# Where the two products of a rotation are summed: moved from GpSimd to VectorE

**Trace summary.** One profiled execution on the slowest core, in us unless ns is written; L12 is line 12 of the kernel. 1 busy time (PEld: TensorE's weight loads), 2 busy tenths in 40 slices (PEclk: granted clock), 3 DMA queues, 4 the chain that ended last, 5 costly groups with the idle time before them and its releaser, 6 DMA issues.

```text
span 3031.7 us, 40129 instructions; the slowest of 8 cores (3011.9 to 3031.7 us)
## 1 busy us (share of the span) xinstructions
PE 2896.6 (96%) x15600; PEld 1384.4 (46%) x15600; DVE 841.3 (28%) x1577; ACT 588.5 (19%) x859; POOL 275.1 (9%) x290
## 2 busy tenths in 40 slices
PE   3888999999998999999999999999999999999999
PEld 1444545545554444444444444444444444444444
DVE  3777545555553000111111111111111112111111
ACT  2665323333332111100000000000000000000000
POOL 0111322222222000000000000000000000000000
PEclk9999999999999999999999999999999999999999
DMA  7311630500123444322222222122212276555553
GB/s 156 88 60 61 105 59 20 99 20 11 35 75 54 125 109 114 65 52 57 61 61 50 59 51 42 31 39 42 42 30 41 74 183 133 122 121 122 121 121 99
DMA packets 75304, 228.16 MB, mean 75 GB/s; under 512 B 8432, under 2 KB 27504, under 8 KB 59888
## 3 DMA queue, kind: packets, MB, share of 16 engines
q0 software_dynamic: 14544, 102.83, 19.7%
q1 hardware_dynamic: 60576, 122.77, 13.6%
HBM read 277.54 MB, written 50.86 MB: 108 GB/s over the span
## 4 chain that ended last, share of the span: by engine, by line
PE 69%; ACT 8%; DVE 8%; issue 7%; DMA 4%; POOL 3%; DVEq 1%; ACTq 0%; POOLq 0%; SPq 0%
PE pb L544 40%; PE pb L570 18%; PE pb L489 7%; PE pb L364 2%; POOL t1q L248 2%; DMA rope<-rope 2%; DMA xb<-x 2%; ACT qkT L799 1%; PE pb L555 1%; DVE t1q L635 1%; DVE bnst L579 1%; POOL S_f L242 1%; ACT exk L839 1%; ACT t1k L840 1%; ACT xnT L783 1%
## 5 line engine op out<-in xcount | busy, mean ns | idle before, releaser
L544 PE MATMUL pb<-xnT,wgu 128*128 128x512 bf16 x5632 | 1215.7, 379 | 0.9 <-ACT sst L852 0.9
L544 PEld LDWEIGHTS pb<-xnT,wgu 128*128 128x128 bf16 x5632 | 551.0, 98 | 665.7 <-issue 1.4
L364 PE MATMUL pb<-wsl,xnT 128*128 128x512 bf16 x3072 | 704.3, 383 | 0.0
L364 PEld LDWEIGHTS pb<-wsl,xnT 128*128 128x128 bf16 x3072 | 294.9, 99 | 324.9 <-issue 13.1
L859 ACT ACTIVATE gs<-pb,sg_sb 128x512 f32<-128x512 f32 x176 | 120.9, 687 | 1087.2 <-PE pb L544 1075.4
L570 PE MATMUL pb<-gub,wdb 128*128 128x512 bf16 x1288 | 287.1, 379 | 0.0
L570 PE MATMUL pb<-gul,wdb 128*128 128x512 bf16 x1176 | 265.4, 381 | 6.9 <-DVE wdb L743 6.9
L761 DVE SCALAR_TENSOR_TENSOR gub<-pb,su_sb,gs 128x512 bf16<-128x512 f32 x92 | 69.1, 751 | 541.4 <-PE pb L544 541.4
L570 PEld LDWEIGHTS pb<-gub,wdb 128*128 128x128 bf16 x1288 | 126.0, 98 | 152.0
L761 DVE SCALAR_TENSOR_TENSOR stag<-pb,su_sb,gs 128x512 bf16<-128x512 f32 x84 | 62.9, 750 | 473.3 <-PE pb L544 473.1
L489 PE MATMUL pb<-yto,wob 128*128 128x512 bf16 x768 | 177.9, 382 | 7.7 <-DMA wob<-wo 7.7
(11 more groups left out here) (98 smaller groups left out, 1894.8 us busy)
## 6 DMA issues: line engine op xcount, KB each, us to landing
wgu<-wgu POOLq DMA_DIRECT2D x44, 1024.0 KB, 8.3
wdb<-wd POOLq DMA_DIRECT2D x16, 1408.0 KB, 11.4
xb<-x SPq DMA_DIRECT2D x16, 1024.0 KB, 6.1
s_sp<-sst SPq DMA_DIRECT2D x16, 1024.0 KB, 7.6
ein_s<-s_sp SPq DMA_DIRECT2D x64, 256.0 KB, 3.7
ein_x<-xT SPq DMA_DIRECT2D x64, 256.0 KB, 5.3
yT<-eg SPq DMA_DIRECT2D x64, 256.0 KB, 5.9
gu_sp<-stag SPq DMA_DIRECT2D x84, 128.0 KB, 2.2
```

The lines of the kernel that those rows point to most:

```text
L364: mm = e.matmul(pb[i][:], xcols(k, c), wsl[slot][:, k * 512:(k + 1) * 512], start=(k == 0), stop=(k == KT - 1))
L544: mm = e.matmul(pb[b][:], wgu[ht % 2][:, a:a + 128], xnT[:, k * L + tb * 512:k * L + (tb + 1) * 512], start=(k == 0), stop=(k == KT - 1))
```

**Old kernel.**

| what | value |
|---|---|
| median of three runs | 3034.0 us |
| the profiled execution's own time | 3033.28 us |
| its span on the slowest core (core 4) | 3031.7 us |
| TensorE matmul, busy in the span | 2896.6 us, 96% |
| VectorE | 841.3 us, 28% |
| ScalarE | 588.5 us, 19% |
| GpSimd | 275.1 us, 9% |
| GpSimd sums of the rotation, q and k | 81.1 and 81.2 us, 64 instructions each, 1267 and 1268 ns of one |
| the window from 250 to 300 us: TensorE, VectorE, GpSimd busy | 40.48, 38.95 and 9.12 us of 50 |
| the window from 400 to 600 us: TensorE, VectorE, GpSimd busy | 191.94, 104.14 and 57.38 us of 200 |

**Reference program.**

```python
xn = _layernorm(x, axis=-1)
...
q = _apply_rope(split(xn @ Wq), cos, sin)      # the same for k; v = split(xn @ Wv)
# _apply_rope: concatenate([xe * c - xo * s, xe * s + xo * c], axis=-1)
beta = jnp.clip(jax.nn.sigmoid(xn @ Wg + bg), 0.8, 0.9995)
phi_q, phi_k = elu(q) + 1.0, elu(k) + 1.0
def step(S, z):                                # once for each of the 2048 tokens
    S = S * b_t[..., None, None] + pk_t[..., :, None] * v_t[..., None, :]
    z = z * b_t[..., None] + pk_t
    y_t = einsum('bhd,bhde->bhe', pq_t, S) / (sum(pq_t * z) + EPS)
s = y @ Wo + bo
...
g = silu(ffn(xn))                              # gate, up, down: 2048 x 5632, weights int - 128
return x + s * g
```

**Modification.** VectorE adds the two products itself, right behind the instructions that write them, after a wait for its own last write. The two sums leave GpSimd's loop, and with them GpSimd's two waits for VectorE in each unit; what is left in that loop is the decay of the state and the issue of the weight loads. The functions, the tiles and the semaphores that the other engines wait for stay as they are.

```diff
@@ GpSimd, loop over w
                         e.wait_ge(s_add, n_state(u))
                         e.tensor_tensor(s3, s3, aC[:, a0:a0 + HG][:, :, None].broadcast_to([128, HG, 129]),
                                         ALU.mult).then_inc(s_mul, 1)
-                    if w < NU:
-                        e.wait_ge(k_rot, w + 1)
-                        e.tensor_tensor(t1k[:], t1k[:], t2k[:], ALU.add).then_inc(k_add, 1)
-                        e.wait_ge(q_rot, w + 1)
-                        e.tensor_tensor(t1q[:], t1q[:], t2q[:], ALU.add).then_inc(q_add, 1)
@@ VectorE
-                def rotate(u, b, t1, t2, rot, mm, fin):
+                def rotate(u, b, t1, t2, rot, add, mm, fin):
...
                     e.tensor_tensor(halves(t2)[:, :, 1, :], p4[:, :, 0, :],
                                     sn[:, None, :].broadcast_to([128, HG, 64]), ALU.mult).then_inc(rot, 1)
+                    e.wait_ge(rot, u + 1)
+                    e.tensor_tensor(t1[:], t1[:], t2[:], ALU.add).then_inc(add, 1)
...
-                        rotate(w, 0, t1k, t2k, k_rot, k_mm, k_fin)
+                        rotate(w, 0, t1k, t2k, k_rot, k_add, k_mm, k_fin)
...
-                        rotate(w, 1, t1q, t2q, q_rot, q_mm, q_fin)
+                        rotate(w, 1, t1q, t2q, q_rot, q_add, q_mm, q_fin)
```

**Effect.** Run time went down by 0.77%.

The changed kernel takes 3007.48 us (median of four runs, 3007.2 to 3013.35) where the kernel before takes 3033.54 us: a ratio of 0.9923, with a 95% interval from 0.9904 to 0.9943, so about 0.8% faster. The profiled execution after took 3007.2 us; its slowest core, core 2, spans 3005.7 us where core 4 of before spanned 3031.7 us, 26.0 us less. The cores lie closer together too: 2999.2 to 3005.7 us instead of 3011.9 to 3031.7 us.

A forecast was written before the change was run, and what follows sets the result against it. It took a VectorE, ScalarE and TensorE chain to set group 0's units and nearly full TensorE to limit later groups; 3 us won against 2 to 4 lost summed to about zero: 3032 us, between 3020 and 3046.

The forecast's parts named there:

- In the three later groups TensorE is busy 193.74 of 200 us and VectorE has half its time free, so little can be won there: Groups 1 to 3: TensorE nearly full, VectorE half free, so moving the sums was expected to win little.
- k's earlier sum, about 0.6 us, and q's added 0.8 us leave the mask 0.2 us later, hidden behind the projection of v: Later groups' units: k's sum 0.6 us earlier, q's adding 0.8, mask 0.2 later, with the projection of v hiding it.
- GpSimd no longer waits for VectorE before it issues the next group's k weights: Start of the kernel: these weights leave near 6 us instead of 89.92 and meet the load of x.
- The loss of 2 to 4 us at the start: Start: early k weights meet the load of x, for which VectorE already waited 9.97 us; estimated loss 2 to 4 us.
- the forecast's rival: Start: early weights hold back x by their whole transfer, some 13 us, never caught up, about 3046 us; no separate chance.
- The 3 us to be won in group 0: First group: q's sum costs about 0.8 us, VectorE's cast returns 1.0; some 0.2 us won in each of 15 units.
- The range: Whole kernel: between 3020 and 3046 us, with chance 0.95 for a time within 2%.

**Why the prediction of no change was wrong.**

The forecast was 3032 us, between 3020 and 3046, that is no change; the kernel took 3007.48 us. The main cause of the gain is that GpSimd was freed from waiting for the rotations, and it paid twice, where the forecast saw nothing: its weight loads left earlier, and its sums left a round of work that was longer than TensorE's own. Issuing the weights of groups 2 and 3 one unit earlier, with nothing else changed, gave 16 us (ratio 0.9946, interval 0.9928 to 0.9964); the sums on VectorE with all loads about as late as before gave 12 us (0.9962, 0.9949 to 0.9975). Against them stand some 6 us lost at the start. 16 + 12 - 6 = 22 us, and the change as a whole gave 0.77% of 3031 us, 23 us.

**"In the three later groups TensorE is busy 193.74 of 200 us and VectorE has half its time free, so little can be won there" was the step that failed first.** A busy share of 97% was taken for a bound, and what it left idle was put at nothing: 6.26 of 200 us is, as an estimate, 19 us over the 600 us of groups 1 to 3, and most of it in that window was one late table of cosines and sines. Nor was TensorE the bound between the late tables. The unit took 12.53 us and TensorE's work needs 12.23: with both sums left on GpSimd and only the loads of groups 2 and 3 issued a unit earlier, TensorE was busy 198.03 of 200 us and the units still took 12.53 us. What set them was a round without a wait for TensorE anywhere: the addition to the state on VectorE, its decay on GpSimd, ScalarE's copies and exponentials of k, final k and the rotation of q on VectorE, GpSimd's sum of q, ScalarE's exponential of q, then final q, output and the next addition to the state on VectorE. On core 4 this goes from one decay at 709.59 us to the next at 722.18, 12.6 us. VectorE's part in it was in the trace: before, VectorE went into the product of k with no idle time, and after, it waits 1.33 us for the projection of k. From the end of q's last product to the exponential it took 1.51 us through GpSimd and takes 0.89 us through VectorE; 0.3 us of that was enough to make TensorE the bound. TensorE's own short waits pointed to the wrong place: with the one ahead of the transposition of y taken away the time did not move (ratio 1.0012).

**"k's earlier sum, about 0.6 us, and q's added 0.8 us leave the mask 0.2 us later, hidden behind the projection of v" was right in its two pieces and in the hiding, not in the balance.** From final k to the mask (VectorE's masking of the scores) it takes 2.67 us instead of 1.87, 0.8 more, and with k's sum on VectorE beside q's the exponential of k starts 0.6 us sooner (2.24 instead of 2.86 us after the product of k). But ScalarE's own turn came sooner too, and from the product of k to the mask it takes 6.30 us instead of 6.61, so the mask comes 0.3 us sooner. These two pieces are why both sums must move. With q's sum alone on VectorE the unit was 12.51 us, because the later mask held up TensorE's recurrence by 0.28 us; with k's sum alone it was 12.53 us, because q's path was as before and GpSimd's sum of k, ready at 712.12 us, had not delayed ScalarE, which came to it at 712.71; with both it is 12.23.

**"GpSimd no longer waits for VectorE before it issues the next group's k weights" was seen, but followed only to the first load.** The same wait stood before the loads of groups 2 and 3. Before, they left 8.0 us after unit 32's first product of k (562.49 against 554.45 us on core 4); after, at about the same moment as that product. The last of these six loads of 1024 KB lands 46 us after the first is issued (608.1 against 562.49 us). Into this time fall, from SyncE's queue, a store of y of 1024 KB, issued 18.7 us after unit 32's first product of k before and 18.0 after, and behind it the rope table (the cosines and sines) of unit 36: the store took 35.2 us to land and the table 23.4 us before, 29.2 and 17.9 after, and each time the table landed 0.2 us behind the store. It came 5.23 us late before and in time after. The Trainium skill says in "DMA: Bandwidth & Descriptors", section "Queues, rings and completion order", that a DMA engine takes turns between the queues that have work, and takes the descriptors of one queue in the order of its ring. The trace agrees as to the order in one queue: 585.16 + 23.4 = 608.6 us for the table, 573.17 + 35.2 = 608.4 us for the store ahead of it; the taking of turns no run here shows by itself.

**The loss of 2 to 4 us at the start, from these early weights meeting the load of x, had the right mechanism and too small a size.** GpSimd issues group 1's k weights at 5.53 us instead of 89.92, VectorE waits 17.66 us for x instead of 9.97, and the first product of k comes 6.1 us later on the median core; nothing of it is caught up later, but it is not the 13 us of the forecast's rival either. With these weights held back the first product was at 64.1 us again and the profiled execution took 2999.76 instead of 3007.2 us.

**The 3 us to be won in group 0, the first group, were wrong in sign.** The forecast had q's sum cost VectorE 0.8 us and a cast beside GpSimd's sum get 1.0 us shorter. The pieces were right: VectorE's sum takes 0.69 us, and the cast that took 1.17 us beside GpSimd's sum takes 0.17. The unit did fall, but by 0.1 us (18.59 to 18.48) instead of 0.2, and many units now take 19.27 us, since TensorE runs through part of them at a lower clock: its transposition of x takes 1.80 us in one of them and 1.06 in one without. Group 0 takes 285.0 us on the median core instead of 282.4. On the cast, the Trainium skill says in "SBUF — State Buffer", section "Who interferes with whom", that a cast of VectorE can run in a mode that needs the pair of ports it shares with GpSimd, and that whoever comes first holds them for the whole instruction; the trace agrees, 1.17 us with GpSimd's sum beside it and 0.17 us without.

**The range was worked out from one core's chain, and the time is that of the slowest of eight.** The late tables cost each core another amount, 6.5 to 15.2 us. Of the 26.0 us between the two profiled executions 9.0 lie behind the start of unit 63, where core 4 of before waited 6.9 us for the weights of the down projection and core 2 of after 1.2 us. In the profiled executions TensorE's longest wait in the down projection on any core, for weights or for a bank, was 1.2 to 2.1 us in the three kernels without late tables, and 4.0 to 7.9 us in the five with them. That cores which drift apart meet worse there fits these numbers but is not shown; no run isolated it.

**What to carry to other kernels.**

Take the length of a unit, not the busy share, to decide which engine sets the pace: look for the engine that enters its unit without waiting for any other, and add up its round, with every handoff in it. When work leaves an engine that also issues loads, list every load in its program behind a wait that goes away, and ask of each what it will run beside and what stands behind it in a queue; here the loads of group 1's k weights, sent out at the start, cost 6 us, and those of groups 2 and 3 gave 16 when they left a unit earlier. If two rounds are nearly as long as the bound, shortening one alone can show nothing at all.

**What was not expected of the hardware.**

In the changed kernel TensorE's granted clock falls in many units of group 0, the first group. In the windows after, TensorE was busy 2.15 us of the 4 us from 226 to 230 us, at a granted clock of 1.00; from 230 to 232 us the clock was 0.58, near the lower of its two levels (1.2 of 2.4 GHz), and from 232 to 236 us 0.78. A unit with such a fall takes 19.27 us, one without it 18.48. TensorE waits 1.8 us on average for the mask in this group after (18.0 us in 10 waits from 120 to 320 us on core 2) and waited 1.46 us before (14.6 us in 10 on core 4). With q's sum alone on VectorE the mean wait was 1.38 us (15.2 us in 11, core 1) and nearly all units of group 0 took 18.48 us; with k's sum alone it was 1.94 us (21.3 us in 11, core 1) and the units went between 18.58 and 19.36 us. So in group 0 more was lost by the clock than was won by the sums, and the falls come with k's sum on VectorE. The length of one pause does not decide it: one unit earlier TensorE was busy 2.16 us of the 4 us from 207.5 to 211.5 us, and the clock stayed at 1.00 until 217.5 us. What exactly lets the clock fall was not tried.
